# The skip term of a state-space layer, moved from VectorE into TensorE's accumulation

## The diff under test

The skip term becomes a matmul with a diagonal matrix of D for each block of 128 channels; GpSimd makes the four matrices once. It is the first to write the block's part of the bank, and the heads accumulate on it. VectorE multiplies the whole bank with the gate in one operation. TensorE's next chunk waits for that operation.

```diff
--- before.py
+++ after.py
@@ -233,6 +233,7 @@
         cb = sb("cb", [P, NXC])
         nw = sb("nw", [P, NZ])
         dpar = sb("dpar", [P, NZ])
+        skip = sb("skip", [P, NZ, P])
         dtb = sb("dtb", [P, 1])
         nega = sb("nega", [P, 1])
         bqk = sb("bqk", [P, 4])
@@ -289,7 +290,6 @@
         btok, gm = arena_d[:, 0:128], arena_d[:, 128:256]
         xw, sdec = arena_d[:, 768:1280], arena_d[:, 1280:1792]
         state = arena_d[:, 1792:2816].rearrange("p (m e) -> p m e", m=2)
-        yv = arena_d[:, 2816:3328].rearrange("p (i t) -> p i t", i=NZ)
         ysq = arena_d[:, 3328:3840].rearrange("p (i t) -> p i t", i=NZ)
         ysq2 = arena_d[:, 3840:4096].rearrange("p (i t) -> p i t", i=2)
         out_sb = arena_d[:, 1024:1024 + SPANS * D].rearrange("p (s d) -> p s d", d=D)
@@ -361,6 +361,7 @@
     first_stat, first_var, first_rstd, first_xn = sem("first_stat"), sem("first_var"), sem("first_rstd"), sem("first_xn")
     wo0_scaled, bo_joined, bv_wide, bv_full, bo_ready = (
         sem("wo0_scaled"), sem("bo_joined"), sem("bv_wide"), sem("bv_full"), sem("bo_ready"))
+    skip_made = sem("skip_made")
     first_x = g.x[:, 0:TT, :]
     conv_loads, small_loads = 4, 14
     cleared_count, made_count = 9, 6
@@ -458,6 +459,9 @@
             nc.gpsimd.tensor_tensor(g.wo0[:, i, :], g.wo0[:, i, :], g.nw[:, i:i + 1].broadcast_to([P, D]),
                                     ALU.mult).then_inc(wo0_scaled, 1)
         nc.gpsimd.tensor_copy(g.mask2[:, :], unseen2).then_inc(bo_joined, 1)
+        for i in range(NZ):
+            nc.gpsimd.tensor_tensor(g.skip[:, i, :], g.identf[:, :], g.dpar[:, i:i + 1].broadcast_to([P, P]),
+                                    ALU.mult).then_inc(skip_made, 1)
         nc.gpsimd.tensor_tensor(g.bo[:, :], g.bo[:, :], bf2, ALU.add).then_inc(bo_joined, 1)
 
     def sizes(act, p):
@@ -618,7 +622,7 @@
     x_turned, bg_ready, s_full, y_full = sem("x_turned"), sem("bg_ready"), sem("s_full"), sem("y_full")
     xdt_ready, bg_read, xw_ready, m_ready = (
         sem("xdt_ready"), sem("bg_read"), sem("xw_ready"), sem("m_ready"))
-    sdec_ready, state_ready, yv_ready, yf_ready = sem("sdec_ready"), sem("state_ready"), sem("yv_ready"), sem("yf_ready")
+    sdec_ready, state_ready, yf_ready = sem("sdec_ready"), sem("state_ready"), sem("yf_ready")
     hhi_ready, hlo_ready = sem("hhi_ready"), sem("hlo_ready")
     hsq_ready, hacc_ready = sem("hsq_ready"), sem("hacc_ready")
     ysq_ready, ysq2_ready, yacc_ready = sem("ysq_ready"), sem("ysq2_ready"), sem("yacc_ready")
@@ -1245,16 +1249,9 @@
 
                 s, cc = divmod(c, TT)
                 dve.wait_ge(y_full, c + 1)
-                if c:
-                    dve.wait_ge(yf_ready, c)
-                for i in range(NZ):
-                    nc.vector.scalar_tensor_tensor(
-                        out=g.yv[:, i, :], in0=g.xs[:, i, P * cc:P * (cc + 1)], scalar=g.dpar[:, i:i + 1],
-                        in1=bank_y[:, P * i:P * (i + 1)], op0=ALU.mult, op1=ALU.add).then_inc(yv_ready, 1)
-                dve.wait_ge(yv_ready, NZ * (c + 1))
                 if s and cc == 0:
                     filled(dve, ("mix", s - 1, TT - 1))
-                nc.vector.tensor_tensor(g.yf[:, :, P * cc:P * (cc + 1)], g.yv[:, :, :],
+                nc.vector.tensor_tensor(g.yf[:, :, P * cc:P * (cc + 1)], bank_y[:, :].rearrange("p (i t) -> p i t", i=NZ),
                                         g.zs[:, :, P * cc:P * (cc + 1)], ALU.mult).then_inc(yf_ready, 1)
 
             def decay_state(c):
@@ -1756,7 +1753,7 @@
                 if t == 0:
                     pe.wait_ge(hss_var, SPANS)
                     pe.wait_ge(bg_read, 2 * NT)
-                    pe.wait_ge(yv_ready, NZ * NT)
+                    pe.wait_ge(yf_ready, NT)
                 if t >= 2:
                     pe.wait_ge(v_read, t - 1)
                 for k in range(KD):
@@ -1874,12 +1871,17 @@
                     pe.wait_ge(m_ready, c + 1)
                     if c:
                         pe.wait_ge(cdec_ready, c)
-                        pe.wait_ge(yv_ready, NZ * c)
+                        pe.wait_ge(yf_ready, c)
+                    if c == 0:
+                        pe.wait_ge(setup.skip_made, NZ)
                     for h in range(NH):
                         i, half = divmod(h, 2)
+                        if half == 0:
+                            nc.tensor.matmul(bank_y[:, P * i:P * (i + 1)], g.skip[:, i, :], g.xs[:, i, cols],
+                                             start=True, stop=False)
                         dst = bank_y[HD * half:HD * (half + 1), P * i:P * (i + 1)]
                         last = nc.tensor.matmul(dst, g.xdt[c % 2][:, HD * h:HD * (h + 1)], g.decay[c % 2][:, h, :],
-                                                start=True, stop=(c == 0))
+                                                start=False, stop=(c == 0))
                         if c:
                             last = nc.tensor.matmul(dst, g.state[:, (c - 1) % 2, HD * h:HD * (h + 1)],
                                                     g.edec[c % 2][:, h, :], start=False, stop=True)
```

## What the kernel has to compute

```python
# d_inner 512 = 8 heads x 64, state 128, sequence 1024, batch 2
y, final_state = ssd(x * dt[..., None], A * dt, Bm, Cm, CHUNK)   # x: [b, l, head, 64]
y = y + x * D_param[:, None]                                      # the skip term
y = y.reshape(b, L, D_INNER)
yf = y * jax.nn.silu(z)                                           # the gate
rrms = jax.lax.rsqrt(jnp.mean(yf * yf, axis=-1, keepdims=True) + 1e-05)
y = yf * rrms * norm_w
return y @ W_out
```

## Where the time went without the edit

| | |
|---|---|
| time, median of 3 runs | 276.56 us (275.89 to 285.59) |
| profiled execution | 275.6 us; span of its slowest core 273.9 us |
| busy over the span | TensorE 82%, VectorE 76%, ScalarE 61%, GpSimd 17% |
| 92 to 102 us: busy | TensorE 8.94, VectorE 9.77, ScalarE 9.97 us; granted clock 1.00 |
| 102 to 112 us: busy | TensorE 7.23, VectorE 9.57, ScalarE 3.46 us; granted clock 0.88 |
| 112 to 122 us: busy | TensorE 10.00, VectorE 8.19, ScalarE 6.35 us; granted clock 0.95 |
| 160 to 170 us: busy | TensorE 10.00, VectorE 9.77, ScalarE 9.17 us; granted clock 1.00 |
| 176 to 184 us: busy (of 8) | TensorE 6.50, VectorE 7.90, ScalarE 0.63 us; granted clock 1.00 |

### Profiler output for the unedited kernel

The page is one execution under the profiler, slowest core; times in us unless marked ns, Lnnn a source line. Parts: engine busy times, 40 slices in busy tenths (PEclk is TensorE's granted clock), DMA queues, the critical chain, the costliest instruction groups (busy, mean ns, idle before and its releaser), DMA issues. The chain is left out here.

```text
span 273.9 us, 4926 instructions; the slowest of 8 cores (269.1 to 273.9 us)
## 1 busy us (share of the span) xinstructions
PE 225.6 (82%) x1709; PEld 138.5 (51%) x1709; DVE 209.0 (76%) x449; ACT 165.8 (61%) x320; POOL 47.6 (17%) x66
## 2 busy tenths in 40 slices
PE   0259679648979987898976989989989889989994
PEld 0134234224436564883442866778835455545652
DVE  0678999996899999799469999996687765786101
ACT  1589997929989993272797798300553322334661
POOL 3104180000310033140011201454131000000000
PEclk9999799797999999799999799999999755799999
DMA  6999440200002022020000021298025910000000
GB/s 162 302 279 315 147 153 4 77 0 0 0 0 79 4 79 78 0 68 11 0 0 1 4 77 32 70 116 84 0 65 91 124 21 0 4 0 3 21 6 19
DMA packets 12935, 17.09 MB, mean 62 GB/s; under 512 B 2856, under 2 KB 10856, under 8 KB 12648
## 3 DMA queue, kind: packets, MB, share of 16 engines
q1 hardware_dynamic: 12910, 16.77, 26.1%
HBM read 12.51 MB, written 0.29 MB: 47 GB/s over the span
## 5 line engine op out<-in xcount | busy, mean ns | idle before, releaser
L1665 PE MATMUL mm<-xnT,win 128*128 128x512 f32 x80 | 39.1, 638 | 0.7 <-DVE x L1241 0.7
L1687 PE MATMUL mm<-xparts,wguT 128*128 128x512 f16 x128 | 31.8, 409 | 6.1 <-DVE h L1516 3.5
L1314 DVE CUSTOM_DVE_ANT_0 hacc<-mm,mask 128x512 bf16<-128x512 f32 x30 | 19.7, 688 | 8.8 <-PE mm L1751 8.8
L1665 PEld LDWEIGHTS mm<-xnT,win 128*128 128x128 f32 x80 | 16.1, 207 | 19.6 <-issue 17.2
L1687 PEld LDWEIGHTS mm<-xparts,wguT 128*128 128x128 bf16 x128 | 13.1, 104 | 24.1 <-issue 7.7
L897 ACT ACTIVATE arena_b<-arena_b,dtok 128x128 f32<-128x128 f32 x64 | 20.9, 391 | 1.5 <-DVE dtok L1409 1.5
L1516 DVE TENSOR_TENSOR h<-hsil,mm 128x512 f32<-128x512 f32 x16 | 10.8, 682 | 8.9 <-ACT hsil L1091 6.2
L802 POOL TENSOR_TENSOR hacc<-hacc,hsq 128x512 f32<-128x512 f32 x6 | 8.3, 1390 | 52.4 <-ACT hsq L1084 41.7
L1968 PE MATMUL bank_s<-xs_mem,arena_c 128*32 128x128 f32 (+3 forms) x384 | 17.1, 277 | 0.0
L812 POOL TENSOR_TENSOR arena_d<-arena_d 128x256 f32<-128x256 f32 x7 | 5.7, 821 | 54.2 <-ACT arena_d L1106 54.2
L1737 PE MATMUL mm<-wo,arena_b 128*128 128x256 f32 x64 | 15.1, 385 | 0.0
(11 more groups left out here) (250 smaller groups left out, 561.7 us busy)
## 6 DMA issues: line engine op xcount, KB each, us to landing
arena_b<-acum_d SPq DMA_DIRECT2D x8, 512.0 KB, 3.7
arena_c<-in_w_gate_up SPq DMA_DIRECT2D x2, 1024.0 KB, 10.0
arena_a<-arena_a SPq DMA_DIRECT2D x12, 128.0 KB, 5.7
arena_b<-arena_a SPq DMA_DIRECT2D x12, 128.0 KB, 5.9
win<-in_W_in SPq DMA_DIRECT2D x1, 1312.0 KB, 15.2
x<-in_u SPq DMA_DIRECT2D x2, 512.0 KB, 10.8
arena_a<-in_w_proj SPq DMA_DIRECT2D x1, 1024.0 KB, 14.9
wqkvT<-in_W_qkv SPq DMA_DIRECT2D x1, 768.0 KB, 9.1
```

What stands on the lines that cost most here:

```text
L1314: nc.vector.tensor_tensor_reduce(junk, bank_of(tile), g.mask1[:, :], 1.0, NEG, ALU.add, ALU.max, col).then_inc(dve_read, 1)
L1665: last = nc.tensor.matmul(bank_of(tile)[0:cols, :], g.win[:, k, c0:c0 + cols], g.xnT[:, k, :], start=(k == 0), stop=(k == KD - 1))
L1687: last = nc.tensor.matmul(bank_of(tile), g.wguT[:, k, col:col + P], part[:, k, :], start=(k == 0 and part is g.xhi), stop=(k == KD - 1 and ...
```

## Measured

The kernel now needs 1.7% more time.

The changed kernel took 281.21 us (median of 4 runs, 279.51 to 282.44), the kernel before 276.50 us in the runs beside it. The ratio is 1.0173, 95% interval 1.0104 to 1.0243: slower by 1.7%, or 4.7 us; whether by more than 2% these runs leave open. The profiled execution took 282.44 us, its slowest core spanned 280.7 us.

A forecast was written before the change was run, and what follows sets the result against it. The prediction took VectorE as the bound in the chunk stages, TensorE close behind. Added matmuls beyond TensorE's waits gave +2.8 us, the clock -1.5 us: +1.3 us, so 277.8 us, range 274.5 to 281.

The forecast's parts named there:

- waits of 1.0 to 2.4 us before the chunks' outputs: Chunk stages: TensorE waits for VectorE before a chunk's output matmuls, 3.5 us in the first stage, 2.5 us in the second.
- VectorE's relief: Chunk stages: VectorE loses four skip operations, about 1.15 us a chunk; the gate's multiply keeps its 0.69 us.
- The strongest case against the forecast: Chunk stages: TensorE's matmuls fit wholly into its waits, VectorE's 2.7 us per stage counts; kernel ends at 271.5 us.
- the estimate that standing between half-width matmuls costs 0.2 us a chunk: TensorE, chunk outputs: full-width matmuls between pairs of half-width ones cost 0.2 us more, making 1.1 us a chunk.
- The matmuls' own price: TensorE, chunk outputs: four added full-width float32 matmuls at 0.23 us each, 0.9 us a chunk.
- TensorE to be full behind both stages: Behind both chunk stages: TensorE is full, so the last chunks' later ends pass on, +2.8 us.
- the prediction's own sum: Whole kernel: +2.8 us from the chunk stages and -1.5 us from the clock give +1.3 us.
- The clock: Behind the wait at 110.30 us: shorter waits may spare the lower clock, -1.5 us, an estimate.
- six groups of records: Behind the wait at 110.30 us: some six groups of four records taking 0.70 us instead of 0.45.
- The diagonals on GpSimd: Making the diagonal matrices falls to GpSimd, busy 17% of the span; no time was added for it.

## Review

### Why the kernel became slower, and more so than predicted

The prediction was slower by 1.3 us, at 277.8 us with a range of 274.5 to 281; measured were 281.2 us. The direction was right and the size was not: the kernel lost 4.7 us.

**The main cause.** The outputs of a chunk took TensorE 1.95 us before and 3.95 us after. Only half of the 2.0 us is the work of the four added matmuls (0.99 us where they stand in a row). The other 1.0 us is that each of them, 128 columns wide, stands between heads that are 64 wide. The heads use one half of the array each, and two of them take the time of one full-width matmul (four records in 0.22 us, against two). Behind heads a full-width matmul adds 0.42 us instead of 0.22, and the first four head records behind it 0.38 us instead of 0.22. With the same matmuls grouped in front of the heads a chunk took 2.94 us, and the kernel's cores 270.5 us at the median instead of 277.8: the loss goes away (the kernel before had 270.4 us beside them). The Trainium skill, TensorEngine Tiling (Array Packing), section Tiling Modes, has the rule: "Changing tiling mode (not just tile) drains the TensorE". The traces agree that every change of width costs, 0.31 to 0.36 us for a change and back. They also show that at a change the weights are loaded only as their matmul starts, and 0.11 us ahead of it elsewhere; they do not show whether the engine is empty in between.

**What bounds the stages.** The prediction took VectorE as the bound with TensorE close behind, from waits of 1.0 to 2.4 us before the chunks' outputs. That held before the change. After it TensorE is busy without a gap from 92 to 122 us, and VectorE waits 3.75 and 2.79 us for it. The three earlier chunks of a stage brought 6.0 us, more than the 3.5 us (first stage) and 2.5 us (second) of waits that could take them in. The fourth chunk of the first stage then started 1.7 us later, not 2.5: another 0.35 us came from a wait of the kernel before that the forecast had not counted, the rest is not assigned. This is that wait, in the timeline of TensorE before:

```profile
106.79 1.10 PE L1866 MATMUL bank_s<-arena_d 128*128 128x512 f32 x2 [0.35 <-DVE arena_d L1498]
```

**VectorE's relief.** Forecast: 1.15 us a chunk, and the multiply at 0.69 us with the bank as operand. Both held: the four operations are gone, the multiply took 0.68 to 0.69 us. The strongest case against the forecast, in which this relief counts in full and the skip matmuls hide in waits, set it at 2.7 us a stage, 5.4 us in all. That was too high: with the skip matmuls left out altogether, the median span of the cores fell by 2.6 us (271.1 to 268.5). The change thus paid 9.1 us for skip matmuls (268.5 to 277.6) to gain 2.6.

**The step that failed** is the estimate that standing between half-width matmuls costs 0.2 us a chunk. It rested on no measured row. It was 1.0 us, five times as much, and so 2.0 us a chunk in place of 1.1. The matmuls' own price, 0.9 us from the 0.23 us of one full-width matmul, was nearly right (0.99 us).

**A second, smaller miss** went the other way. The prediction held TensorE to be full behind both stages, and passed the whole loss of the first stage on to the second. The fourth chunk's output ended about 2.6 us later (it started 1.7 us later, and its mean length went from 3.0 to 3.95 us), yet the fifth chunk started only 1.3 us later. Between the stages TensorE had waited for VectorE, and after the change it did not (timeline of TensorE, before and after):

```profile
124.37 7.13 PE L1665 MATMUL mm<-xnT,win 128*128 128x512 f32 x16 [0.73 <-DVE x L1241]
...
126.75 7.13 PE L1662 MATMUL mm<-xnT,win 128*128 128x512 f32 x16
```

This took in 0.7 us (0.72 to 0.73 us on seven cores, 0.26 us on the eighth); two longer waits there, 1.38 us for ScalarE and 2.42 us for VectorE, stand in both kernels, and the other 0.6 us is not assigned. With 2.0 us a chunk in the prediction's own sum (4.5 us in the first stage, 5.5 in the second, less 1.5 by the clock) it would have come to +8.5 us, where the cores showed +6.2 and the timed runs +4.7. So errors of opposite sign kept the forecast as near as it was.

**The clock.** The forecast was that shorter waits spare the slower stretch before the fourth chunk's output, worth 1.5 us. The stretch from 102 to 112 us went from a granted clock of 0.88 to 1.00, as forecast. The forecast took six groups of records at 0.25 us each, from the lengths of the records (0.70 against 0.45 us). From start to start a slow group took 0.43 us instead of 0.22, and not every core had six of them: the fourth chunk's output had taken 1.92 to 3.57 us on the eight cores before, mean 3.0. So about 1.1 us were to be had, and 1.3 us on the slowest core, not 1.5.

**The diagonals on GpSimd** were held to be free, and were: GpSimd took 4.4 us for them from 38.7 us on, and the first chunk's output started 0.1 us later than before.

### What to carry to other kernels

Price added matmuls by where they stand: among matmuls that use half of the array, a full-width one cost 0.22 us and its two changes of width 0.31 to 0.36 us. Put them together, or give them the width of their neighbours. And moving work from a busy engine to one that waits pays only up to the length of those waits, here 2.5 to 3.5 us a stage against 6 us of added work in the three chunks ahead of the last. With the four full-width matmuls put together ahead of the heads, 3 us of added work, the exchange came out about even (median span of the cores 269.8 against 271.1 us, and 270.5 against 270.4 in a repeat); that this is because the receiving engine was nearly as full as the one relieved is argued from the busy times, not tested.

### What was not expected of the hardware

Eight half-width matmuls, each directly ahead of its head, beat four full-width ones between the heads: 3.04 us a chunk against 3.95. Their records started 0.05 us apart, so that a pair took the time of one full-width matmul, and no width changed. The accumulation of a head right behind the matmul that had just written its columns cost nothing that shows: with each full-width matmul moved one block away from its heads, the step from it to the next heads stayed at 0.42 us.
